# The sixth expert's share moves from ACT and GpSimd to DVE, with the pieces around it re-placed

### Which function is being tuned?

```python
# layer 0: x (8, 512, 128)
xn = layernorm(x)
s = attention(xn)                 # 16 heads of 8
z = xn
for _ in range(2):                # two FFN rounds
    zn = rmsnorm(z, norm_w)
    combine = combine_weights(zn) # (tokens, 8 experts)
    h = silu(einsum('td,efd->tef', zn, w1))
    y = einsum('tef,edf->ted', h, w2)
    z = z + einsum('ted,te->td', y, combine)
x = x + s * silu(z)
# layer 1
xn = layernorm(x)
s = phase_memory(xn)              # magnitude, cumulative sums over the sequence, rotation, LayerNorm, GELU MLP
w = top2(sigmoid(xn @ router_w.T))
g = silu(sum_e w[:, e] * (relu(xn @ w1[e]) ** 2 @ w2[e]))
x = x + s * g
```

### Which lines change?

The sixth expert (number 5) of each round is no longer weighted by ACT and added by GpSimd: DVE does both in four operations, one for each token tile, at the point of chunk 14. The tables of points change as well: units, late pieces, and three places in the attention's steps.

```diff
--- before.py
+++ after.py
@@ -230,7 +230,7 @@
 
 
 
-        ACT_EXPERTS = 6
+        ACT_EXPERTS = 5
         ACT_SHARES = 6
         ROUND_HEADS = (8, 8)
         ROUND_HEAD0 = (0, 8)
@@ -256,18 +256,18 @@
         FFN_ORDER = [("f", 0), ("f", 1), ("f", 2), ("f", 3), ("y", 0), ("y", 1), ("f", 4), ("f", 5), ("y", 2), ("y", 3),
                      ("f", 6), ("f", 7), ("y", 4), ("y", 5), ("y", 6), ("y", 7)]
         V_AT, MPT_C, NEG_AT, NEXT_AT, EARLY = (1, 2, 19, 27, ())
-        UNIT_AT = (2, 3, 3, 6, 7, 7, 8, 8, 10, 12, 13, 13, 15, 16, 18, 18, 18, 19, 20, 22, 23, 25, 26, 27, 28, 29, 30, 30, 31, 31, 32, 32)
-        PE_AT = dict(back=0, on=1, att=2, yT=5, mag=5, lg=5, ph=7, f=(7, 8, 9, 11, 13, 14, 17, 18), y=(11, 12, 15, 16, 19, 21, 22, 25), stats=26, hidden=(26, 28), gT=(30, 30), mlp=33)
+        UNIT_AT = (2, 3, 3, 6, 7, 7, 8, 8, 11, 15, 15, 15, 15, 16, 18, 18, 18, 19, 20, 22, 23, 25, 26, 28, 29, 30, 30, 31, 31, 32, 32, 33)
+        PE_AT = dict(back=0, on=0, att=2, yT=5, mag=5, lg=6, ph=7, f=(7, 8, 9, 11, 13, 14, 17, 19), y=(11, 12, 15, 16, 19, 21, 22, 25), stats=26, hidden=(26, 28), gT=(30, 30), mlp=33)
         PE_LAST = dict(back=0, on=1, att=4, yT=5, mag=5, lg=5, ph=6, f=(7, 8, 9, 11, 13, 14, 17, 19), y=(11, 12, 15, 16, 19, 21, 22, 23), stats=26, hidden=(26, 30), gT=(30, 30), mlp=32, cols=(21, 25, 25, 25), hid=(21, 23, 26, 29))
-        ACT_AT = dict(gate=0, hT=0, yT=4, tg=5, turns=15, sqrt=7, relu=(8, 9, 9, 11, 14, 15, 18, 19), w=(12, 13, 17, 18, 21, 22), squares=21, mix=25, gelu=29, gT=(31, 31))
+        ACT_AT = dict(gate=0, hT=0, yT=5, tg=5, turns=13, sqrt=6, relu=(8, 9, 9, 11, 14, 15, 18, 19), w=(12, 12, 17, 18, 21, 22), squares=21, mix=25, gelu=29, gT=(31, 31))
         ACT_LAST = dict(gate=2, hT=0, yT=4, tg=5, turns=14, sqrt=7, relu=(6, 8, 8, 10, 11, 14, 17, 18), w=(12, 13, 14, 14, 15, 18), squares=20, mix=28, gelu=29, gT=(30, 31))
-        DVE_AT = dict(sums=0, norm=0, x1=2, yn=3, split=3, sg=5, acc=5, phase=7, residue=9, rank=9, cw2=11, wgt=12, wc=12, mem_r=12, mem_i=17, recip=12, mem=17, rot_a=21, rot_b=22, share=(25, 25), var=26, ga=27, out=32)
+        DVE_AT = dict(sums=0, norm=0, x1=2, yn=3, split=3, sg=5, acc=4, phase=7, residue=10, rank=9, cw2=11, wgt=12, wc=12, mem_r=14, mem_i=14, recip=14, mem=17, rot_a=21, rot_b=23, share=(23, 25), var=27, ga=27, out=34)
         DVE_LAST = dict(sums=0, norm=0, x1=2, yn=3, split=3, sg=5, acc=4, phase=7, residue=9, rank=9, cw2=10, wgt=11, wc=12, mem_r=12, mem_i=16, recip=13, mem=17, rot_a=19, rot_b=26, share=(22, 22), var=26, ga=28, out=29)
-        POOL_AT = dict(scale=3, xin=2, c0=4, sigmoid=5, c1=8, rot=19, sum01=22, sumsq=21, sum23=22, mixed=(14, 15, 16, 19, 20), var=24, ynb=30)
+        POOL_AT = dict(scale=3, xin=5, c0=4, sigmoid=6, c1=8, rot=19, sum01=22, sumsq=21, sum23=22, mixed=(14, 15, 16, 19, 20), var=24, ynb=30)
         POOL_LAST = dict(scale=3, xin=3, c0=4, sigmoid=5, c1=8, rot=19, sum01=22, sumsq=23, sum23=22, mixed=(14, 15, 16, 17, 18), var=23, ynb=24)
         UNIT_FIRST = (7, 7, 7, 7, 8, 8, 8, 9, 9, 11, 12, 13, 14, 16, 18, 18, 18, 19, 20, 22, 24, 25, 26, 27, 28, 29, 30, 31, 31, 32, 33, 33)
         SET_AT = dict(trig=6, v_hi=6, v_lo=9, scale=8, consts=17, rows=19, w1g=22, sin=7)
-        C_AT = dict(T=3, q=4, k=6, zT=7, logits=8, tanh=14)
+        C_AT = dict(T=3, q=3, k=4, zT=7, logits=8, tanh=14)
 
         turn, x_order = {}, []
         for loop in range(LOOPS):
@@ -1403,10 +1403,11 @@
                     tt(mp[:, :, 2 * n:3 * n], mrest[:, :, 0:n], mp[:, :, n:2 * n], ALU.subtract
                        ).then_inc(w.mp_ok, 1)
 
-                def shares(loop):
-
-                    e.wait_ge(w.za_ok, of.za_ok + ACT_EXPERTS * (loop + 1))
-                    for ex in range(ACT_EXPERTS, E0):
+                def shares(loop, experts):
+
+                    if ACT_EXPERTS in experts:
+                        e.wait_ge(w.za_ok, of.za_ok + ACT_EXPERTS * (loop + 1))
+                    for ex in experts:
                         n = (E0 - ACT_EXPERTS) * loop + ex - ACT_EXPERTS
                         e.wait_ge(w.y_ps, of.y_ps + E0 * loop + ex + 1)
                         bank = x_of("y", loop, ex)
@@ -1427,8 +1428,10 @@
                         e.wait_ge(w.qkv_ps, of.qkv_ps + 3)
                         e.tensor_copy(v_aug[:, :, 0:HD], ps_s[:, 2, :].rearrange("p (a v) -> p a v", v=HD)
                                       ).then_inc(w.v_ok, 1)
+                    if c == 2 * ACT_EXPERTS + 4:
+                        shares(loop, (ACT_EXPERTS,))
                     if q == C0:
-                        shares(0)
+                        shares(0, range(ACT_EXPERTS + 1, E0))
                         e.wait_ge(w.z_ok, of.z_ok + (E0 - ACT_EXPERTS) * NT)
                         sum_squares(w.ssq_ok)
                     if q == C0 + 1:
@@ -1455,7 +1458,7 @@
                         late(b - 1, q, DVE_AT)
                     if not b:
                         constants(q)
-                shares(1)
+                shares(1, range(ACT_EXPERTS + 1, E0))
                 negated_maxima(1)
                 e.wait_ge(w.mpt_ps, of.mpt_ps + 2)
                 e.wait_ge(w.m_out, of.m_out + 16)
```

### Where does the old version spend its time?

The page is one execution under the profiler, slowest core; times in us unless marked ns, Lnnn a source line. Parts: engine busy times, 40 slices in busy tenths (PEclk is TensorE's granted clock), DMA queues, the critical chain, the costliest instruction groups (busy, mean ns, idle before and its releaser), DMA issues.

```text
span 1235.9 us, 19106 instructions
## 1 busy us (share of the span) xinstructions
PE 1115.4 (90%) x7002; PEld 728.1 (59%) x7002; DVE 859.7 (70%) x1903; ACT 770.7 (62%) x1450; POOL 406.1 (33%) x347
## 2 busy tenths in 40 slices
PE   5899998999989998999999999899998999899767
PEld 4664476735767266753667446674576726676246
DVE  8675598556986489764895668955698647975173
ACT  2547674576755866478654777557674586646753
POOL 3222153413443143521525115252244314251033
PEclk9999998999999999999989999899998999999978
DMA  5100200011000110002000020001100010000000
GB/s 210 36 2 16 75 1 3 1 40 59 1 2 10 54 36 1 3 11 72 17 1 3 11 88 1 3 1 37 62 1 2 9 53 30 1 3 11 1 1 9
DMA packets 21572, 30.10 MB, mean 24 GB/s; under 512 B 2628, under 2 KB 17349, under 8 KB 21221
## 3 DMA queue, kind: packets, MB, share of 16 engines
q1 hardware_dynamic: 21480, 28.89, 7.2%
HBM read 20.07 MB, written 8.81 MB: 23 GB/s over the span
## 4 chain that ended last, share of the span: by engine, by line
PE 67%; ACT 17%; DVE 11%; issue 3%; POOL 1%; ACTq 0%; POOLq 0%; DVEq 0%
PE ps_u L621 18%; ACT probs L912 9%; PE ps_u L718 6%; PE ps_u L416 5%; PE ps_s L637 4%; PE ps_u L417 4%; PE ps_s L705 4%; PE ps_u L420 4%; DVE smax L1391 3%; PE ps_m L381 2%; PE ps_y L557 2%; PE ps_m L557 2%; PE ps_y L511 1%; ACT part_y L880 1%; PE ps_m L511 1%
## 5 line engine op out<-in xcount | busy, mean ns | idle before, releaser
L1391 DVE TENSOR_REDUCE smax<-ps_s 128x2 f32<-128x1024 f32 x256 | 305.0, 1218 | 98.4 <-PE ps_s L637 97.5
L912 ACT ACTIVATE probs<-ps_s 128x1024 f32<-128x1024 f32 x256 | 244.5, 1025 | 46.4 <-PE ps_s L705 45.8
L621 PE MATMUL ps_u<-w_sb,hid 128*128 128x128 f32 x2048 | 251.0, 277 | 17.6 <-ACT hid L896 9.8
L621 PEld LDWEIGHTS ps_u<-w_sb,hid 128*128 128x128 f32 x2048 | 245.0, 192 | 37.1 <-ACT hid L896 19.5
L896 ACT ACTIVATE hid<-ps_u 128x512 f32<-128x512 f32 x256 | 151.4, 598 | 163.3 <-PE ps_u L420 162.0
L975 POOL TENSOR_TENSOR z<-z,part_y 128x512 f32<-128x512 f32 x96 | 124.9, 1301 | 226.2 <-ACT part_y L880 224.2
L880 ACT ACTIVATE part_y<-ps_u,cw 128x128 f32<-128x128 f32 x384 | 109.4, 370 | 93.9 <-PE ps_u L621 88.4
L718 PE MATMUL ps_u<-probs,v_aug 128*32 128x512 f32 x1024 | 136.4, 605 | 7.1 <-ACT probs L912 7.1
L416 PE MATMUL ps_u<-x_hi,w_hi 128*128 128x512 f32 x256 | 124.4, 486 | 9.7 <-ACT hid L896 5.9
L705 PE MATMUL ps_s<-q_st,k_st 64*128 64x512 bf16 x512 | 90.4, 385 | 24.2 <-ACT probs L912 21.8
L637 PE MATMUL ps_s<-k_st,q_st 64*128 64x512 bf16 x512 | 94.2, 403 | 13.9 <-DVE smax L1391 13.7
(11 more groups left out here) (292 smaller groups left out, 1843.5 us busy)
## 6 DMA issues: line engine op xcount, KB each, us to landing
scr_q<-work SPq DMA_DIRECT2D x8, 384.0 KB, 2.8
scr_k<-work SPq DMA_DIRECT2D x8, 384.0 KB, 2.5
q_st<-scr_q SPq DMA_DIRECT2D x32, 96.0 KB
k_st<-scr_k SPq DMA_DIRECT2D x32, 96.0 KB
x_next<-in_x SPq DMA_DIRECT2D x8, 256.0 KB, 2.7
q_st<-scr_q SPq DMA_DIRECT2D x32, 64.0 KB
k_st<-scr_k SPq DMA_DIRECT2D x32, 64.0 KB
out<-outb SPq DMA_DIRECT2D x8, 256.0 KB, 2.7
```

The costliest lines, as they stand in the source:

```text
L621: i = e.matmul(bank[:, t * P:(t + 1) * P], hid[:, m % RING, t * P:(t + 1) * P], w2_sb[:, m, :], start=c == 0, stop=c == 1)
L912: a(probs[:, v % 2, 2 * pair:2 * pair + 2, :], ps_s[:, 2 * pair:2 * pair + 2, :], ACT.Exp, scale=float(HD) ** -0.5).then_inc(w.p_ok, 1)
L1391: e.tensor_reduce(smax[:, t, first:first + 3:2], ps_s[:, bank:bank + 2, :], AX.X, ALU.max).then_inc(w.max_ok, 1)
```

### What were the times without the change?

| | |
|---|---|
| time, median of 3 | 1236.42 us (1236.1 to 1237.84) |
| the profiled execution's own time | 1238.01 us |
| its span | 1235.9 us |
| mean granted TensorE clock | 0.969 |
| busy: PE | 1115.4 us (90%) |
| busy: DVE | 859.7 us (70%) |
| busy: ACT | 770.7 us (62%) |
| busy: POOL | 406.1 us (33%) |
| chain that ended last | PE 67%, ACT 17%, DVE 11%, issue 3%, POOL 1% |

### What happened to the run time?

Run time went up by 3.9%.

The changed kernel took 1284.92 us (1284.11 to 1285.75, 4 runs) beside 1236.51 us for the kernel before: a ratio of 1.0393 with a 95% interval of 1.0376 to 1.0409. The change makes the kernel 3.9% slower, 48.4 us.

The account below looks back on a forecast made before the run. TensorE is busiest, but the serial turn between rounds (last expert, DVE maxima, shares, norm, split, next chunk) adds time. Terms of +3.9 minus 0.3, about +3.6 us in seven batches, +25, halved to +14: 1250 us, range 1228 to 1266.

Parts of the forecast that it names:

- the sum of the terms: Whole batch: terms of +3.9 minus 0.3, about +3.6 us in each of seven batches, +25 us.
- TensorE gains under 0.3 us a batch from the work taken off ACT and GpSimd: Each round: 4 x 0.37 us of ACT and a 1.3 us GpSimd addition removed; gain under 0.3 us a batch.
- Three maxima add 3.7 us to the turn: Between the rounds, last expert to shares: four units at point 15, three more maxima, 3 x 1.22 = 3.7 us.
- Units leaving the busy stretch give 0.6 us ahead of the turn: Ahead of the turn: three units' matmuls leave busy stretches, so experts end earlier; only 0.6 us credited.
- Nothing is lost at the start of a batch but 0.5 us for the copy of yT behind the second expert's scalings: The copy of yT on ACT comes behind the second expert's four scalings instead of ahead: +0.5 us.
- TensorE's clock stays as it was: TensorE over the whole kernel: the prediction held no term for a changed clock.
- The scan taken from in front of the split of round two's input into a high and a low part gives 1.1 us: In the turn: the scan of 1.22 us ahead of the split is gone, minus 1.1 us.
- DVE's two maxima and its share of the sixth expert cost 0.7 us at the end of round two: End of round two: two maxima precede the sixth expert's 1.1 us share, whose bank chunk 15 wants: about +0.7 us.
- The q product behind its transposes costs 0.8 us: Attention: the q product follows its transposes at once and waits out DVE's copy of 0.69 us: +0.8 us.
- Seven batches count, and half of the sum is absorbed by slack: Whole kernel: +25 us over seven batches, halved to +14 because some will be absorbed by slack.
- The strongest other way: Two 1.14 us scalings per batch were on the path: 18 us off, half real, 1227 us; chance of faster 0.27.

### Why was the prediction wrong?

The direction was right and the size was not: 1250 us was forecast, 1228 to 1266 us the range, 1284.9 us the time.

**The main cause.** The change comes as a share moved to DVE and as a set of moved points that clear DVE's queue for it, and the moved points cost the time. With all new points and the sixth expert left on ACT and GpSimd the kernel took 1282.5 us, 1.0386 (1.0365 to 1.0408) times the kernel before; the whole change took 1284.9 us, 1.0393 (1.0376 to 1.0409) times. The largest single part is the move of units 8 to 12 from points 10 to 15 to points 11 and 15: alone, on the kernel before, it made 1265.8 us of 1237.2 (1.0227, 1.0192 to 1.0262), and all moves without it made 1260.2 us. It puts three more maxima of 1.22 us between the last expert of round one and the shares that the whole turn waits for. That stretch grew from 1.5 to 5.1 us in each of seven batches. Next come 1.5 us of half clock behind expert 4, 1.3 us in the attention, 1.2 us at the start and 0.9 us at the end of round two; 1.1 us were gained ahead of the turn and 1.0 us behind it, which makes 6.4 us a batch.

**Why the points had to move.** The share moved alone, with the old points, took 1338.3 us, 1.0833 times (1.0801 to 1.0864). Expert 5's bank is the one chunk 15 needs, and the share stood on DVE behind a reciprocal of 3.32 us and two maxima; TensorE waited up to 6.5 us for it, 70 us in 16 waits, and 1.8 us in two waits in the changed kernel. So the moves buy back 100 us of the share's price and cost nearly half of it themselves.

**Where the forecast fell short.** The step that failed is the sum of the terms, which put the clock and the transposes at the start of a batch at nothing and the attention too low, and after it the halving of that sum. The sum was 3.6 us in each of seven batches, 25 us; the period of a batch grew by 6.4 us, and the seven batches by 44 us. So some 19 of the 35 us that it fell short are missing from the sum itself. Another 11 us were lost by halving it for slack (half of 25 is 12.6, and 14 was written), and 4 us by leaving out batch 0. Unhalved, the sum would have given 1262 us, still too low.

Step by step:

- *TensorE gains under 0.3 us a batch from the work taken off ACT and GpSimd.* Too low: with the points equal, expert 5's start to expert 7's end took 8.3 us with this work on DVE and 9.15 us with it on ACT, 0.8 us a batch. The time of the kernel showed none of it (1.0393 beside 1.0386), as batch 0 got 2.6 us longer and the half clock came in seven batches instead of four.
- *Three maxima add 3.7 us to the turn.* Right: 3.6 us from the last expert's end to the shares.
- *Units leaving the busy stretch give 0.6 us ahead of the turn.* Wrong: with these units moved alone, expert 5's start to expert 7's end took 9.46 us, as before, and ahead of expert 4 TensorE's idle time grew from 1.40 to 1.82 us, by what the unit there had filled.
- *Nothing is lost at the start of a batch but 0.5 us for the copy of yT behind the second expert's scalings.* This is a step that failed, as the last expert of the changed kernel ended 1.6 us later than before. The transposes of the normalised heads at point 0, which were not in the sum, cost 0.9 us up to expert 0, where TensorE waited 0.68 us for DVE. The copy of yT (the second layer's transposed input) cost 0.6 us, and half of that came back by expert 4.
- *TensorE's clock stays as it was.* It was put at nothing without being named, and it is the largest term that the sum lacked: half clock behind expert 4 made the way to expert 5 7.82 instead of 6.28 us in each of seven batches, 11 us. No row of before shows it.
- *The scan taken from in front of the split of round two's input into a high and a low part gives 1.1 us.* The split started 1.2 us sooner behind the scaled copy, but at the second chunk of round two only 0.7 us of it were left. Three maxima stood there, and they waited for the units' matmuls behind the router's product, not for the split.
- *DVE's two maxima and its share of the sixth expert cost 0.7 us at the end of round two.* Measured 0.86 us, and the nearness is luck, as the cause is another: with the new points and the sixth expert on ACT the same stretch cost 0.80 us. The last unit, moved from point 32 to 33, has its matmuls there ahead of a product of the second layer, and TensorE did not stand idle for the share.
- *The q product behind its transposes costs 0.8 us.* TensorE was idle for 0.78 us there, as forecast, but the attention as a whole grew by 1.3 us; with the q and k products back at their steps the 1.3 us were gone. Where the other 0.5 us lie was not traced.
- *Seven batches count, and half of the sum is absorbed by slack.* Wrong in both. Halving rested on no row, and the terms stood in serial stretches: the 3.7 us of maxima came out at 3.6 us and the 0.78 us wait in full. Batch 0 was left out because its points are old, but it reads the sixth expert on DVE as well and the attention's steps are new for it too; it lost 4.2 us.

**The strongest other way** was that ACT's scalings of 1.14 us lay on the path. In part they did, by 0.8 us a batch with equal points, and yet no run with them off ACT was faster than its counterpart with them on ACT: 1284.9 beside 1282.5 us with all new points, 1266.6 beside 1260.2 us with all but the units' points, 1338.3 beside 1237.1 us with the old ones.

**Why the parts do not add up.** In the changed kernel, putting back the units, the q and k products or the pieces at the start of a batch gave 18.3, 20.3 and 18.9 us one by one and 23.6 us together. Each one alone ended the half clock behind expert 4 in six or seven of seven batches, 9 to 11 us that can be gained once only. And with all three back, TensorE waited 2.2 us for the share again, as two maxima stood ahead of it.

**What stays open.** The half clock behind expert 4 came only where units 8 to 12 are moved: in 15 of the 35 batches profiled with them at their new points, after 1.82 us of idle time of TensorE, and in none of 35 with them at their old points, after 1.40 us. Why it came in seven batches of one such kernel and in none of another was not settled; the instructions ahead of it in the batch do not decide it. It wasn't tried whether the points can be set so that neither the wait of chunk 15 nor the maxima in the turn appear.

### What carries over to other kernels?

Work given to an engine that executes in order is priced by what stands in front of it when somebody waits for its result, not by its own time: 1.1 us of DVE work cost TensorE waits of up to 6.5 us. Clearing that queue moves the other work somewhere, so look first at where it lands: three maxima of 1.22 us, in a serial stretch, cost 24 us over the kernel, while the offloaded work gave 0.8 us a batch. And a sum made of waits that the busiest engine stands in isn't to be discounted for slack: here such terms came out in full.

### What did the runs show of the hardware?

TensorE's granted clock can change with shifts of the schedule that lie far away. In the changed kernel it fell to half, 1.2 GHz, behind expert 4 of round one, in each of seven batches, after TensorE had been idle for 1.82 us. In the five profiled kernels in which that idle time is 1.40 us, it did not fall there in any batch; in the five with 1.82 us it fell in seven, four, three, one and none of seven. With only the q and k products of the attention put back, the instructions of the round and their distances up to that point are the same, the idle 1.82 us too, and yet the same 4 us ran at full clock in six of seven batches:

```profile
627.20:631.20 4.00, 4.00 (x30) 3.52 (x31) 2.95 (x5) 2.24 (x7) 0.71 (x1) 1.00 0.00 0
```

Those 4 us begin with the sixteen matmuls of expert 4, which took 2.05 us at full clock and 2.99 us where the clock fell among them. An edit elsewhere in the period could so add or take 1.54 us in each batch, some 10 us over the kernel: a run of one edit that moves the period carries this beside its own effect. It can differ between executions of one kernel too: with the units moved alone, four executions took 1260.36, 1263.43, 1268.25 and 1269.19 us, at mean granted clocks of 0.974, 0.970, 0.963 and 0.958.

TensorE's own waits for DVE's maxima nearly doubled (engine, line, releaser, us in total, times, longest); this is from the changed kernel, where it was 13.7 us in the kernel before:

```profile
PE ps_s L637 <- DVE smax L1391: 26.4, 32, 1.3
```

DVE was busy for only 68% of the span.
